# Eight head pairs scored through folded keys, with the front of the kernel reordered

**Profiler page.** How to read it: one execution, slowest core, us unless ns; L and a number is a source line. 1 busy time by engine, 2 the same in 40 slices (tenths; PEclk the granted TensorE clock), 3 DMA queues, 4 the chain that set the end, 5 groups by cost and what they waited for, 6 DMA issues and landing times.

```text
span 95.4 us, 1809 instructions; the slowest of 8 cores (93.4 to 95.4 us)
## 1 busy us (share of the span) xinstructions
PE 82.4 (86%) x659; PEld 59.1 (62%) x659; DVE 60.0 (63%) x157; ACT 47.2 (49%) x127; POOL 29.3 (31%) x62
## 2 busy tenths in 40 slices
PE   0787746899796999879999989999989999899990
PEld 0655523324563586358688778898867547678890
DVE  0349798991997694977055974876796970771011
ACT  5012544766899469569651118077569722106000
POOL 5195600199353000013012659229580000200000
PEclk9999999556998599999999999999999999999999
DMA  2789965999999999999920000000000000000001
GB/s 57 105 227 250 241 131 193 389 287 248 312 287 336 363 330 266 241 371 357 358 113 7 0 0 0 0 0 0 7 0 0 0 0 0 0 0 7 0 21 34
DMA packets 5268, 13.21 MB, mean 138 GB/s; under 512 B 1390, under 2 KB 2478, under 8 KB 4876
## 3 DMA queue, kind: packets, MB, share of 16 engines
q1 hardware_dynamic: 5260, 13.10, 46.9%
HBM read 12.97 MB, written 0.13 MB: 137 GB/s over the span
## 4 chain that ended last, share of the span: by engine, by line
PE 51%; DVE 17%; issue 14%; ACT 7%; POOL 5%; DMA 3%; POOLq 1%; SPq 0%; DVEq 0%
PE PB L914 27%; PE PA L914 19%; DVE mx L696 5%; DMA ctx<-in_ctx 3%; PE PA L917 3%; ACT W1T L495 3%; DVE arena L798 1%; DVE arena L800 1%; ACT L516 1%; POOL arena L430 1%; DVE arena L839 1%; DVE lu_b L770 1%; PE PB L917 1%; ACT arena L513 1%; POOL arena L442 1%
## 5 line engine op out<-in xcount | busy, mean ns | idle before, releaser
L430 POOL TENSOR_TENSOR arena<-arena 96x512 f32<-96x512 f32 x7 | 8.9, 1265 | 9.9 <-DVE arena L800 9.8
L362 POOL TENSOR_TENSOR rv<-rv,neghalf 128x1 f32<-128x1 f32 x4 | 2.2, 561 | 24.6 <-DVE rv L647 24.5
L798 DVE TENSOR_TENSOR arena<-PB,rope_s 96x512 f32<-96x512 f32 x8 | 5.5, 686 | 5.8 <-PE PB L914 5.8
L914 PE MATMUL PA<-xT,wq_s 128*128 128x128 f32 x64 | 9.0, 283 | 0.0
L914 PE MATMUL PB<-arena,kcq_s 128*96 128x128 f32 x64 | 8.6, 277 | 0.0
L914 PEld LDWEIGHTS PA<-xT,wq_s 128*128 128x128 f32 x64 | 7.8, 191 | 1.1 <-issue 0.7
L914 PE MATMUL PB<-x 128*128 128x256 f32 (+1 forms) x16 | 5.8, 503 | 3.0 <-DMA x<-in_x 3.0
L917 PE MATMUL PA<-cst,arena 128*128 128x128 f32 x48 | 7.6, 289 | 0.7 <-ACT W1T L495 0.7
L914 PEld LDWEIGHTS PB<-arena,kcq_s 128*96 128x96 f32 x64 | 7.3, 163 | 0.7 <-issue 0.6
L917 PEld LDWEIGHTS PA<-cst,arena 128*128 128x128 f32 x48 | 5.5, 147 | 3.7 <-ACT arena L489 1.7
L914 PE MATMUL PA<-arena 48*128 48x128 bf16 (+2 forms) x72 | 5.3, 267 | 2.3 <-DVE mx L696 1.0
(11 more groups left out here) (231 smaller groups left out, 190.3 us busy)
## 6 DMA issues: line engine op xcount, KB each, us to landing
wq_s<-in_wq_t SPq DMA_DIRECT2D x4, 512.0 KB, 14.8
kcq_s<-in_kcq SPq DMA_DIRECT2D x4, 384.0 KB, 17.2
wo_s<-in_wo_t SPq DMA_DIRECT2D x2, 512.0 KB, 11.3
wo_s<-in_wo_t SPq DMA_DIRECT2D x1, 1024.0 KB, 9.3
arena<-in_upq_t SPq DMA_DIRECT2D x1, 1024.0 KB, 14.8
arena<-in_dnq_t SPq DMA_DIRECT2D x1, 1024.0 KB, 13.8
arena<-in_w SPq DMA_DIRECT2D x1, 768.0 KB, 7.1
w_in<-in_w SPq DMA_DIRECT2D x1, 704.0 KB, 11.5
```

What stands on the lines that cost most here:

```text
L430: gp.tensor_tensor(qr[n % QR_RING][0:HALF], qr[n % QR_RING][0:HALF], tt[n % TT_RING][0:HALF], ALU.add).then_inc(qr_ready[n], 1)
L798: v.tensor_tensor(dst, q, cos.unsqueeze(1).broadcast_to([HALF, 2, 2 * P]), ALU.mult)
L914: return nc.tensor.matmul(out_, lhsT, rhs, start=start, stop=stop, skip_group_check=True)
```

**Timings so far.**

| What | Value |
|---|---|
| Time, median of 3 (lowest, highest) | 96.48 us (96.03, 97.41) |
| Profiled execution | 97.32 us, span of its slowest core 95.4 us |
| Spans of the 8 cores | 93.4 to 95.4 us |
| PE, DVE, ACT, POOL busy | 86%, 63%, 49%, 31% of the span |
| Power on POOL (L362), 4 of them | 561 ns each |
| Mean granted TensorE clock, 8 cores | 0.945 to 0.964 of full speed |
| Chain that ended last, by engine | PE 51%, DVE 17%, issue 14%, ACT 7%, POOL 5%, DMA 3% |
| `T` copy on ACT (L478) | 1008 ns each |

**Task.**

```python
x = x + tanh(g_xattn[0]) * L0_xattn(layernorm(x), ctx, ctx)        # 32 query heads, 8 kv heads of width 8
x = x + tanh(g_ffn[0]) * L0_ffn(layernorm(x), w_gate_up, w_down)   # int8 quant-dequant of x, w1, h, w2; silu(gate) * up
x = x + tanh(g_xattn[1]) * L1_xattn(layernorm(x), ctx, ...)
x = x + tanh(g_ffn[1]) * L1_ffn(layernorm(x), ...)                 # 4-bit weights, LoRA, relu

def L1_xattn(hidden_q, kv_c, Wq, w_kc_q, w_kc_kv, W_qr, W_kr, Wo):   # 16 heads
    q_hk = (hidden_q @ Wq.T).reshape(B, S, 16, 128)
    q_big = rope(einsum('bshk,hkq->bshq', q_hk, w_kc_q))             # width 192
    kv_r = rope(kv_c)
    q_r = einsum('bshq,hqr->bhsr', q_big, W_qr)                      # width 64
    k_r = einsum('bld,hdr->bhlr', kv_r, W_kr)
    attn = softmax(einsum('bhsr,bhlr->bhsl', q_r, k_r))
    ctx_lat = einsum('bhsd,hkd->bhsk', einsum('bhsl,bld->bhsd', attn, kv_r), w_kc_kv)
    return concat_heads(ctx_lat) @ Wo.T
```

**Patch.** All eight pairs use folded keys: `projected1`, `qpT` and the transposed W_qr go, `T` has four groups (two in the space of w2 and W1T), and every score of a group of heads has one bank. The power of the first normalisation moves ahead of the context split on GpSimd. The maxima of w1 come in three parts, loads stay in two. The first residual and its statistics are made in halves. Warming matmuls are fewer at the start, and three stand among the layer-0 scores. The banks of the w1 transposes, of the input and hidden transposes and of the down product change, the folds of the output weights move behind the down product, and some waits go with that.

```diff
-WPARTS = ((0, 6), (6, OC))
+WPARTS = ((0, 2), (2, 6), (6, OC))
+WLOADS = ((0, 6), (6, OC))
...
+        T_groups = [T[:, 0:4, :], T[:, 4:8, :],
+                    w2_in[:].rearrange("p a f -> p (a f)")[:, 0:8 * P].rearrange("p (h c) -> p h c", h=4),
+                    W1T[:].rearrange("p c f -> p (c f)").bitcast(F32)[:, 0:8 * P].rearrange("p (h c) -> p h c", h=4)]
-        xqT_bank, xT3_bank, xT4_bank = ([bank[i][:, 0:P] for i in pair] for pair in ((3, 2), (2, 1), (5, 2)))
-        hqT_bank = [bank[i] for i in (0, 1, 6)]
+        xT3_bank, xT4_bank = ([bank[i][:, 0:P] for i in pair] for pair in ((2, 1), (5, 2)))
+        xqT_bank = [bank[i][:, 0:P] for i in (2, 6)]
+        dn0_bank = bank[0][:, 0:D]
+        hqT_bank = [bank[i] for i in (3, 2, 4)]
-        weight_bank = [bank[(1, 3)[r % 2]] for r in range(WROUNDS)]
+        weight_bank = [bank[(1, 3, 4)[r % 3]] for r in range(WROUNDS)]
...
# GpSimd
             pool.wait_ge(pool_setup, 7)
+            power(0)
...
             pool.wait_ge(k_part, 2)
-            power(0)
...
# ScalarE: keys1(1) behind the two hqT copies
             queries1(0)
             fold_T(1)
             queries1(1)
+            fold_T(2)
+            queries1(2)
+            fold_T(3)
             fold_out(2)
             fold_out(3)
-            queries1(2)
             queries1(3)
             queries1(4)
-            projected1(0)
-            projected1(1)
             sc.activation(junk[:, 0:1], junk[:, 1:2], ACT.Exp)
             queries1(5)
+            queries1(6)
             exp1(0)
-            queries1(6)
             queries1(7)
-            projected1(2)
             exp1(1)
-            projected1(3)
...
# VectorE
-            k0, k1 = EARLY, WPARTS[0][1]
-            link(v.tensor_reduce(w1c[:, 0, k0:k1], w1_in[:, k0:k1, :], X, ALU.max, apply_absolute_value=True))
+            link(v.tensor_reduce(w1c[:, 0, 1:2], w1_in[:, 1:2, :], X, ALU.max, apply_absolute_value=True))
             scales_of_maxima(w1c, *WPARTS[0], w1_scaled)
+            row_scales(w1_in, w1c, *WPARTS[1], w1_scaled)
             dve.wait_ge(l_w1[1], 16)
-            row_scales(w1_in, w1c, *WPARTS[1], w1_scaled)
+            row_scales(w1_in, w1c, *WPARTS[2], w1_scaled)
...
+                c = slice(i * P, (i + 1) * P)
+                dve.wait_ge(gates_ready, 2)
+                link(v.scalar_tensor_tensor(x1[:, c], at0[:, c], tx[:, 0:1], x0[:, c], ALU.mult, ALU.add))
+                v.bn_stats(st_x1[:, i], x1[:, c]).then_inc(at0_taken, 1)
             dve.wait_ge(at0_taken, 2)
-            dve.wait_ge(gates_ready, 2)
-            link(v.scalar_tensor_tensor(x1[:], at0[:], tx[:, 0:1], x0[:], ALU.mult, ALU.add))
-            moments(1, x1[:])
+            link(v.bn_aggr(mv[1][:], st_x1[:]))
...
# TensorE
-            keep_warm(4, bank[7])
+            keep_warm(3, bank[7])
...
-            keep_warm(2, bank[7])
+            mm(bank[7][:, 0:P], x0[:, 0:P], x0[:, 0:P])
...
             scores0(2)
+            keep_warm(1, bank[5])
             shifts0(0)
             scores0(3)
+            keep_warm(1, bank[5])
             pe.wait_ge(sel_ready, 1)
             scores0T(0)
+            keep_warm(1, bank[5])
             scores0T(1)
...
-            pe.wait_ge(w1T_ready, WROUNDS)
+            pe.wait_ge(at0_taken, 2)
             pe.wait_ge(xq_ready, 1)
+            pe.wait_ge(w1s_ready, 1)
             for c in range(DC):
                 tr(xqT_bank[c], xqm[:, c * P:(c + 1) * P]).then_inc(xqT_full, 1)
...
+                    if i == 0:
+                        pe.wait_ge(w1T_ready, WROUNDS if half else 4)
...
-            pe.wait_ge(w2s_ready, 1)
-            for h in range(4):
-                fold_out(h)
-            pe.wait_ge(w2T_ready, 3)
-            pe.wait_ge(krT_ready, 1)
             for c in range(IC):
                 if c % HQ_CHUNKS == 0:
                     pe.wait_ge(hq_ready, c // HQ_CHUNKS + 1)
+                if c == 4:
+                    pe.wait_ge(w2T_ready, 1)
                 w = P if c < IC - 1 else ILAST
                 ins = tr(hqT_bank[c // 2][0:w, c % 2 * P:(c % 2 + 1) * P], hqm[:, c * P:c * P + w])
-            fold_out(4)
-            fold_out(5)
+            pe.wait_ge(w2s_ready, 1)
+            fold_out(0)
+            fold_out(1)
+            pe.wait_ge(w2T_ready, 3)
             for c in range(IC):
...
             ins.then_inc(dn0_full, 1)
+            for h in range(2, 6):
+                fold_out(h)
             fold_out(6)
             fold_out(7)
...
+                pe.wait_ge(T_ready, n // 2 + 1)
+                pe.wait_ge(qr_ready[n], 1)
+                for e in range(2):
+                    for hf in range(2):
+                        ins = mm(score_of(2 * n + e), qr[n % QR_RING][0:HALF, e, hf * P:(hf + 1) * P],
+                                 T_groups[n // 2][0:HALF, n % 2 * 2 + e, hf * P:(hf + 1) * P], hf == 0, hf == 1)
                 ins.then_inc(s1_full, 1)
...
             pe.wait_ge(T_ready, 1)
+            fold_T(2)
+            queries1(2)
+            pe.wait_ge(T_ready, 2)
+            fold_T(3)
+            pe.wait_ge(T_ready, 3)
             for h in range(8, H1):
                 fold_out(h)
-            pe.wait_ge(T_ready, len(TGROUPS))
+            pe.wait_ge(T_ready, NTG)
             up_scales(0)
             up_scales(1)
-            queries1(2)
+            queries1(3)
             pe.wait_ge(up_dequant, 1)
             big(0)
```

More of the change, by code:

```diff
@@ L39 @@
 OC = FO // P
-WPARTS = ((0, 6), (6, OC))
-EARLY = 1
+WPARTS = ((0, 2), (2, 6), (6, OC))
 NWP = 3 * OC
+WLOADS = ((0, 6), (6, OC))
 WROUNDS = (OC + 1) // 2
@@ L62 @@
 QR_RING, TT_RING = 4, 3
-TGROUPS = ((2, 3), (6, 7))
-T_PAIRS = [n for g in TGROUPS for n in g]
-Q_PAIRS = [n for n in range(NR) if n not in T_PAIRS]
+NTG = NR // 2
 POOL_ADDS = 7
@@ L82, with stacked_ffn_attention_kernel @@
 DNB = 4
-def stacked_ffn_attention_kernel(nc, x, ctx_kv, consts, shift_masks, expand, g_xattn, g_ffn, w1, w2, wkr, wqr, wqr_t, wo_t, kckv, wq_t, kcq, rope_q,
+def stacked_ffn_attention_kernel(nc, x, ctx_kv, consts, shift_masks, expand, g_xattn, g_ffn, w1, w2, wkr, wqr, wo_t, kckv, wq_t, kcq, rope_q,
                                  up_a, up_b, dn_a, dn_b, b_up, b_dn, upq_t, dnq_t, scales, out):
@@ L138, in stacked_ffn_attention_kernel @@
         krT = sb("krT", [P, HP, P])
-        wkr_s, wqr_s = sb("wkr_s", [P, HP // 2, P]), sb("wqr_s", [P, HP // 2, DCQ])
-        wqrT_s, qpT = sb("wqrT_s", [HALF, H1 // 2, 2, R]), sb("qpT", [P, HP // 2, P])
+        wkr_s, wqr_s = sb("wkr_s", [P, HP // 2, P]), sb("wqr_s", [P, HP, DCQ])
         T = sb("T", [P, H1 // 2, 2 * P])
@@ L154, in stacked_ffn_attention_kernel @@
         std3 = sb("std3", [P, LRP])
+        st_x1 = sb("st_x1", [P, 2, 6])
         st = [sb(f"st{n}", [P, 7]) for n in range(4)]
@@ L201, in stacked_ffn_attention_kernel @@
         l_x, l_ctx, l_const, l_gates = sem("l_x"), sem("l_ctx"), sem("l_const"), sem("l_gates")
-        l_w1, l_w2, l_kr, l_out = many("l_w1_", 2), sem("l_w2"), sem("l_kr"), many("l_out", 3)
-        l_wq, l_kcq, l_rope, l_wqrT, l_small = many("l_wq", NG), many("l_kcq", NG), sem("l_rope"), sem("l_wqrT"), sem("l_small")
+        l_w1, l_w2, l_kr, l_wqr, l_out = many("l_w1_", 2), sem("l_w2"), sem("l_kr"), sem("l_wqr"), many("l_out", 3)
+        l_wq, l_kcq, l_rope, l_small = many("l_wq", NG), many("l_kcq", NG), sem("l_rope"), sem("l_small")
         l_lu, l_expand = sem("l_lu"), sem("l_expand")
@@ L234, in stacked_ffn_attention_kernel @@
         nm1_ready, exp1_done, rs1_ready, norm1_ready = sem("nm1_ready"), sem("exp1_done"), sem("rs1_ready"), sem("norm1_ready")
-        qp_full, qp_ready = sem("qp_full"), sem("qp_ready")
         pT_full, pT_ready, pv1_full = sem("pT_full"), sem("pT_ready"), sem("pv1_full")
@@ L252, in stacked_ffn_attention_kernel @@
         rope_bank = [bank[6 + n % 2] for n in range(NR)]
-        qp_bank, odd_bank = bank[4], bank[5]
+        T_groups = [T[:, 0:4, :], T[:, 4:8, :],
+                    w2_in[:].rearrange("p a f -> p (a f)")[:, 0:8 * P].rearrange("p (h c) -> p h c", h=4),
+                    W1T[:].rearrange("p c f -> p (c f)").bitcast(F32)[:, 0:8 * P].rearrange("p (h c) -> p h c", h=4)]
         out1, out1_mean = bank[6][:, 0:D], bank[6][:, D:D + 1]
@@ L272, in score_of @@
             at = k - SGROUPS[g][0]
-            if k // 2 in T_PAIRS:
-                return score_bank[g][:, at * P:(at + 1) * P]
-            return (odd_bank if k % 2 else score_bank[g])[:, at // 2 * P:(at // 2 + 1) * P]
+            return score_bank[g][:, at * P:(at + 1) * P]
         query0_bank = [t.bitcast(BF16) for t in bank[4:6]]
@@ L298, in load_w1 @@
             def load_w1(i):
-                k0, k1 = WPARTS[i]
+                k0, k1 = WLOADS[i]
                 load(w1_in[:, k0:k1, :], w1[:, k0:k1, :], l_w1[i])
@@ L327, in _ @@
             load_out(8, H1, l_out[2])
-            load(wqr_s[:], wqr, l_kr)
+            load(wqr_s[:], wqr, l_wqr)
             load_wq(0)
@@ L334, in _ @@
             load_kcq(1)
```

(88 more changed lines are left out.)

**Outcome.** Run time went up by 2.7%.

The kernel after took 101.06 us (median of 4, 99.28 to 102.87) against 96.26 us before (median of 4, 96.03 to 97.41). The ratio is 1.027, interval 1.0186 to 1.0355: slower.

A forecast was written before the change was run, and what follows sets the result against it. It took TensorE, 86% busy, to bound most of the span, with a serial chain between engines ahead. With the clock held, 1.5 - 1.4 - 2.0 - 0.5 gave -2.4 us; it forecast 94.3 us, range 93.0 to 96.4 us.

The forecast's parts named there:

- Layer 1 adds 1.5 us of TensorE work: Layer 1: four more folded pairs, each 1.45 against 1.08 us for a projected pair, add about 1.5 us to a full TensorE.
- little comes back: Layer 1: TensorE did not await the copies of projected queries that go, so dropping them saves little; no size given.
- Power first saves 1.4 us: First normalisation: VectorE waits 2.03 us for GpSimd's 0.56 us power behind two context operations; putting it first saves about 1.4 us.
- The fillers hold the clock, about 2 us: TensorE from 16 to 23 us, at 0.54 of full clock: three fillers in earlier gaps, if they hold it, give about 2 us.
- The clock, once held, stays: Ahead of layer 1: unstated assumption behind the sum that a clock held by the fillers stays held; no size given.
- Folds behind the down product and the dropped w2 wait give 0.5 us: Ahead of layer 1: moving folds behind the down product and dropping the wait for the transposed w2 gives about 0.5 us.
- Early input transposes give nearly nothing: Input transposes: starting them earlier gains nearly nothing, as VectorE is still reducing w2 when they are done.
- The rival named for slower: Clock falls as before; two more folded-key copies on ScalarE, 1.0 us each, delay query copies: 97.6 us; slower by over 2% 0.10.
- the sum without the held clock: Whole kernel: the terms summed without the clock gain, -0.4 us; held somewhat less likely than the sum with the clock held.

**Why the prediction was wrong.**

It forecast 94.3 us: a gain ahead of layer 1 of 3.9 us (1.4 from the earlier power, 2.0 from the clock, 0.5 from moved folds) less 1.5 us paid in layer 1. From 96.48 us that sum gives 94.1 us. The kernel became slower, at a ratio of 1.027. The main cause is layer 1: its part of the change (folded keys for all eight pairs, the new order of scores, the loads), put alone into the kernel before, took 98.69 against 96.86 us, ratio 1.0211. The gain that was to pay for it did not reach the slowest core: all that the change does ahead of layer 1, put alone into the kernel before, took 96.79 us with the early warming matmuls kept, ratio 1.0005, and 100.46 us with them cut as the change has it, ratio 1.0321; both have the three new fillers. In the whole change the cut explains little of the 1.027, as with the early warming put back it still took 99.17 us, ratio 1.0237. What the cut costs shows in the profiled execution of 102.87 us, in which two cores that start slowly end at 98.9 and 100.7 us and the others at 94.1 to 96.5 us.

- **Layer 1 adds 1.5 us of TensorE work.** The work was near that: 1.26 us more busy time. The step that failed is "little comes back", read as no new waits: 0.87 us of idle time came on top, 2.1 us in all (42.03 against 39.90 us). A folded pair puts the scores straight behind the rope sum; the second group's maxima then wait 0.65 us for the first exponentials, and TensorE 0.86 us, in place of 0.25 us, for a copy behind the second ones. With half the contraction of four pairs left out, 1.55 us of work less gave 0.90 us. The front part adds 0.4 us more to layer 1: 40.28 us with it alone against 39.90, of which 0.31 us is a new wait of the first key fold for ScalarE's copies of the output weights, whose folds now stand behind the down product.
- **Power first saves 1.4 us.** This term failed. VectorE's wait of 2.03 us, from which it was read, was that of one core, whose context came late; the other seven waited 0.79 to 0.86 us. With the power first all eight wait 0.75 us, so seven of eight gain 0.1 us at most. Nor did the late core lag behind at the scores: its last twenty score matmuls start at 16.95 us, and at 16.57 to 17.44 us on the others.
- **The fillers hold the clock, about 2 us.** The size is about right where the clock holds; what failed is that it would hold on the cores that set the time. On core 6 of the changed kernel fillers take 0.70 us, the last twenty score matmuls 1.39 us, the clock reads 1.00, the 2.4 GHz level, and layer 1 starts at 37.38 us, against 39.75 us on core 6 before, where the twenty took 2.25 us. That this is mostly clock shows on one core with the front as before, in the kernel with folded keys and half of four pairs' scores left out: it ran the twenty in 1.70 us, at a granted 0.76 from 16 to 23 us, and started layer 1 at 37.51 us. On core 7 of the changed kernel the same fillers take 1.22 us and the twenty 2.25 us, what they took before at a granted 0.50, the 1.2 GHz level; layer 1 starts there at 44.02 us. Ahead of that, the change had taken four warming matmuls of 128x256 down to three and two down to a quarter of their work. With those put back, all eight cores of the profiled execution run the fillers in 0.70 us. The Trainium skill's page "TensorE: Matmul & The Clock Gate" says in its Part 1, The HAM clock gate, that "the default state is throttled, and activity releases the throttle". The fillers of up to 1.22 us with the warming cut, and of 0.70 us on every core with it put back, agree with it.
- **The clock, once held, stays.** Not said in words, but the sum needed it. With the front part alone and early warming, all cores read 0.76 to 1.00 from 16 to 23 us (0.50 to 0.60 before), but seven of eight read 0.50 to 0.72 from 28 to 34 us, where seven of eight read 1.00 before. Ahead of the gate product TensorE waits 1.0 to 1.3 us for VectorE there, 0.3 to 0.4 us before; the one core that kept its clock has this wait too. Six more fillers there brought 1.00 on all cores and 95.87 us, ratio 0.9885 to the kernel before, in place of 1.0005. So even with the clock held the front gives about 1 us and not 3.9.
- **Folds behind the down product and the dropped w2 wait give 0.5 us.** Mis-sized: from the first gate product to layer 1 it is 9.26 us on a core at full clock, 9.38 before, so 0.1 us. The wait of 0.38 us for w2 had been read from the weight loads; the matmuls of the kernel before run through it without a gap. After, they wait 0.90 us for VectorE at the hidden transposes, and 0.19 in place of 1.06 us ahead of layer 1.
- **Early input transposes give nearly nothing.** Right: TensorE is ready sooner and waits 1.25 us while VectorE reduces w2.

The rival named for slower, ScalarE's added copies holding up the queries, is not what happened: no wait of the queries for them is among TensorE's waits in layer 1. Its 97.6 us are 1.5 us above the sum without the held clock, and no row gives that 1.5 us.

What stays open: how the 2.1 us of layer 1 divide without any rest between work and the softmax order, as folding and the new order were never run apart; why one core starts fast and another not, as no run controlled the start; and what the three fillers or the earlier power do by themselves, as neither was run alone.

**What to carry to other kernels.**

Before a wait or a clock read on one core is put into a sum, read it on every core: the wait of 2.03 us stood on one core, the other seven had 0.79 to 0.86 us. When a term rests on TensorE's clock, read the duration of equal matmuls on every core, since the slowest sets the time: the warming matmuls cut from the start saved nothing on a fast core (layer 1 starts at 37.38 us without them and at 37.41 with them), while the slowest core started layer 1 at 44.02 us without them and at 40.12 us with them. In these runs the fillers moved the fall of the clock from 16 to 28 us, so the sparse stretches behind must be looked at too. When a multiplication is replaced by a longer one with fewer copies, follow the softmax groups behind it: here 0.87 us of waits came on top of 1.26 us of work.

**What the runs showed of the hardware that was not expected.**

- Cores that run one program differ by 6.6 us in one execution (94.1 and 100.7 us), all of it ahead of layer 1; the time then is that of the unlucky core. With the front part alone it is 4.9 us (92.4 and 97.3 us).
- The granted clock of one core read 1.00 from 16 to 23 us although its twenty score matmuls took 2.25 us, as at a granted 0.50, and not 1.39 us. The Trainium skill, "TensorE: Matmul & The Clock Gate", Part 1, warns in its trace caveats that such events have been "observed to be unreliable" on trn2. These durations beside the one reading agree with it.
- A filler costs 0.70 us on a core that is fast and 1.22 us on one that is slow. On core 7 three of them, 3.7 us of work, did not bring the fast level before the last twenty score matmuls, which took 2.25 us.
- With the kernel's front unchanged, one core, at a granted 0.76 from 16 to 23 us, started layer 1 at 37.51 us, while seven of eight cores of the kernel before, at 0.50 to 0.60, started it at 39.2 to 39.9 us.
